# A PixArt block on one core: comparison and count of the top-16 test regrouped, two attention groups loaded a stage earlier

## The chip, the cores and the metric

One NeuronCore of a Trainium2 chip runs the whole block. The metric is the device time of one execution in microseconds (us); the time before is 1584.13 us, the median of 3 runs (1579.43 to 1588.28). The five engines are called PE (TensorE), DVE (VectorE), ACT (ScalarE), POOL (GpSimd) and SP (SyncE, which issues every DMA here).

## The reference, cut to what matters

B = 4 sequences of L = 512 rows and C = 256 channels, a context of 1601 rows, H = 16 heads of D = 16, WIN = 128, SHIFT = 64, TOPK = 16, HID = 1024, all in float32.

```
m = silu(mod) @ w_ada + b_ada            # 9 vectors of C for each sequence: shift, scale, gate x 3
h = _ln(x) * (1 + sc_msa) + sh_msa
qkv = roll(h @ w_qkv + b_qkv, -SHIFT)    # windows of 128 rows, full softmax in each window
x = x + (roll(o, SHIFT) @ w_so + b_so) * g_msa
h = _ln(x) * (1 + sc_mca) + sh_mca
scores = (h @ w_q + b_q) . (context @ w_k + b_k) / 4          # per head 512 x 1601
top_s, top_i = top_k(scores, 16); attn = softmax(top_s); o = attn @ v[top_i]
x = x + (o @ w_co + b_co) * g_mca
h = _ln(x) * (1 + sc_mlp) + sh_mlp
x = x + (silu(a) * b @ w_m2 + b_m2) * g_mlp
```

## The kernel before, in words

The kernel is one program of six blocks that follow each other. At the end of a block all engines meet; at the start of the next one SP first raises every semaphore created since the last block by one (`set_to_one`), and the engines of most blocks wait until it has then raised `s_begun`. Waits are written out by hand, as counts of semaphores (`at(n)` is n + 1).

1. **Modulation** (0 to 41 us of the trace). The weights of `w_ada` are fetched, the nine vectors are computed, and SP issues the loads of x, of the first context and of the projection weights.
2. **Projection** (41 to 208 us). For each of 4 sequences PE computes keys and values of the context (8 tiles of keys, `kc_d`; values `vc_d`) and then queries, keys and values for self-attention. Each result of 128x512 is split into three bfloat16 parts by ACT, DVE and POOL (`split_scalar`, `split_vector` with its subtraction at L393, `split_pool` at L401) and written to DRAM by SP (`qs_d`, `ks_d`, `vs_d`). At the block's end SP waits until all of it has landed (L540 to L543).
3. **Self-attention** (208 to 322 us). 64 units (4 sequences x 16 heads) are worked on in 16 groups of 4. There are 6 buffers for queries, keys and values of a group (`Q`, `K`, `V`), and all six are first filled here, by `load(g, k)` at L731 to L737: 3 DMAs a group. `scores(g)` on PE (L888) needs group g; DVE reduces the maxima (L832); POOL splits them in parts (L679 to L686); PE turns them (L895), DVE copies them into the rows below the queries (L826), PE computes the shifted scores (L909), ACT the exponentials (L872), PE the products (L926), ACT copies them out (L864) and SP stores them (`os_d`, L755). Constant rows (-1 in `K` and `KX`, 1 in `VO` and `VX`) are set by memsets of DVE and POOL in this block. Sums and inverse denominators of a sequence are fetched back (`fetch_sums`, `store_inverses`, `fetch_inverses`) and multiplied on POOL (`quotient`, L793); that of the third sequence is the last work of POOL in this block. At its end SP waits for the last stores (`s_st`).
4. **Queries** (322 to 393 us). For each sequence: output projection of self-attention, residual, layer norm, queries in three parts (`qc_d`). SP loads the keys and values of the first four units of cross-attention, and, after the stores of the third sequence, their queries (`load_queries`, 12 DMAs at L660).
5. **Cross-attention** (393 to 1371 us), the function `cross_attention()`. 64 units of one head. The scores of a unit are 4 windows of 128 rows by 1601. For each window w, ACT copies the scores from PSUM into `S` (L1276). DVE finds the 16th largest of each row: 16 instructions MAX8 over 101 elements each (`runs`, L1166, in four parts of four), and, one window behind and placed between these parts, `choice`: the 8 largest candidates (part 0, L1179), their removal (part 1, L1183), the next 8 (part 2, L1187), and in part 3 the comparison of all 129 candidates with the 16th value (L1193, one TENSOR_SCALAR a window, written as 3 x 43 into `reach`). POOL then marks the keys that lie below the 16th value, with two instructions a window over 1601 elements (`marks`, L1121 and L1125), and splits the maxima of the unit before its last window (`parts_of_maxima`). PE sums `reach` over the rows (L1352) and turns the maxima (L1356, in `maxima`); DVE adds the sums to one number (`count`, L1215) and reads it into a register (`check`); if any row had run out of candidates, the marks are made anew, otherwise `s_ok` is raised (L1228). In the order of DVE, step u works on runs of unit u + 1: window 3 of unit u is chosen in w == 0, `count(u)` comes in w == 2 after part 0, `check(u)` in w == 2 before part 2. PE's step u (13 key tiles, `shifted`, L1365 and L1368) waits for `s_ok` and for the last mark of unit u (`s_pick`); POOL's first mark of unit u waits for the last `shifted` of unit u - 2, whose marks lie in the same buffers.
6. **MLP** (1371 to 1581 us). Output projection of cross-attention, layer norm, gated MLP, stores.

Of the kernel before, what the change touches and what calls it, by code (L numbers as in the profile page):

```python
# [23 lines left out]
F32 = mybir.dt.float32  # L24
BF16 = mybir.dt.bfloat16
ALU = mybir.AluOpType
# [18 lines left out]
def build(nc, x, cond, ctx, w_ada, b_ada, w_qkv, b_qkv, w_so, b_so, w_q, b_q, w_kv, b_kv,  # L45
# [14 lines left out]
    with ExitStack() as top:  # L60
# [102 lines left out]
        wm2 = sbuf(top, "wm2", [P, HC, C])  # L163
        wco = sbuf(top, "wco", [P, KC, C])
# [5 lines left out]
        gb = sbuf(top, "gb", [P, C])  # L170
        spare = sbuf(top, "spare", [P, 3 * KC * L])
# [9 lines left out]
        s_minus = sem(top, "s_minus")  # L181

        QX = [sbuf(top, f"QX{k}", [P, L], BF16) for k in range(SLOTS)]
        early = top.enter_context(ExitStack())
        wqkv = sbuf(early, "wqkv", [P, KC, 3 * C])
        wkv = sbuf(early, "wkv", [P, KC, 2 * C])
# [8 lines left out]
        with ExitStack() as s:  # L195
            wa = sbuf(s, "wa", [P, KC, NMOD * P])
            bar = sbuf(s, "bar", [1, NMOD * P])
            condT = sbuf(s, "condT", [P, KC, B])
            sl = sbuf(s, "sl", [P, KC, B])
            rows = sbuf(s, "rows", [B, NMOD * P])  # L200
# [34 lines left out]
            def _(pool):  # L235
# [8 lines left out]
                nc.gpsimd.tensor_scalar(negbig[:, :], ident[:, :], -BIG, None, ALU.mult).then_inc(s_id, 1)  # L244

# [61 lines left out]
        def norm_buffers(s):  # L307
# [5 lines left out]
            t["xn"] = sbuf(s, "xn", [P, NT, C])  # L313
            t["hT"] = sbuf(s, "hT", [P, KC, L])
# [46 lines left out]
        def split_buffers(s, parted):  # L361
            t = {"psP": [psum(s, f"psP{k}", [P, L]) for k in range(2)],
                 "T": [sbuf(s, f"T{k}", [P, L]) for k in range(2)],
                 "R": [sbuf(s, f"R{k}", [P, L]) for k in range(2)],
                 "parted": parted}
# [119 lines left out]
        with ExitStack() as s:  # L485
            t = norm_buffers(s)
            f = split_buffers(s, s_kparted)
            bqks = sbuf(s, "bqks", [P, 2 * KC])
            cT = sbuf(s, "cT", [P, KC, NK * P])
            vhs = sbuf(s, "vhs", [P, HEADS, NT, HD])  # L490
# [3 lines left out]
            s_bs, s_z, s_v, s_vc, s_vcd, s_vsd = (  # L494
                sem(s, n) for n in ("s_bs", "s_z", "s_v", "s_vc", "s_vcd", "s_vsd"))
# [3 lines left out]
            NV = NK + NT  # L499
            gw = [min(GT * P, LC - g * GT * P) for g in range(NG)]  # L500
# [17 lines left out]
            def _(sp):  # L518
                def body(b, more):
# [4 lines left out]
                    for j in range(JC):  # L524
# [163 lines left out]
        with ExitStack() as s:  # L688
            G = 4
            NG = U // G  # L690
            LOADS = 3
            NS = 6
            GB = HEADS // G
            ROWS_AT = 2 * GB
            BIAS_AT = (ROWS_AT + 2, ROWS_AT + 3, ROWS_AT + 4, ROWS_AT + 6)
            Q = [sbuf(s, f"Q{k}", [P, G * L], BF16) for k in range(NS)]
            K = [sbuf(s, f"K{k}", [P, G * L], BF16) for k in range(NS)]
            V = [sbuf(s, f"V{k}", [P, G, NT * HD]) for k in range(NS)]
            VO = [sbuf(s, f"VO{k}", [P, G * NT, 2 * HD]) for k in range(NS)]
            W = sbuf(s, "W", [P, 2 * G, L])  # L700
            OL = [sbuf(s, f"OL{y}", [P, L]) for y in range(2)]
# [12 lines left out]
            s_ld = [sem(s, f"s_ld{k}") for k in range(NS)]  # L714
            s_st = [sem(s, f"s_st{y}") for y in range(2)]
            (s_set, s_kset, s_vone, s_vo, s_sc, s_mx, s_chain, s_mt, s_qb, s_b, s_e, s_pv, s_ol) = (
# [1036 lines left out]
```

## Time and profile before

| what | value |
|---|---|
| median of 3 runs | 1584.13 us |
| the profiled execution's own time | 1582.86 us |
| its span, first to last instruction | 1581.0 us |
| mean granted TensorE clock | 0.954 of 2.4 GHz |
| busy share of the span | PE 84%, DVE 77%, POOL 66%, ACT 64% |

The busy shares are means over blocks with different limits. The cross-attention block, from about 395 to 1371 us, is 62% of the span, so the shares within it count for more than these. Between the blocks stand stretches of some us in which no engine computes; they are read from a timeline of each engine, not from the shares.

### The profile page before, as it was taken

How to read it: one execution, taken by the hardware profiler on the slowest of the kernel's cores; microseconds unless marked ns; L12 is line 12 of the kernel's file. 1: busy time of each engine (PE TensorE's matmuls, PEld its weight loads, DVE VectorE, ACT ScalarE, POOL GpSimd, SP SyncE). 2: the span in 40 equal slices, each digit the busy share in tenths (PEclk: the TensorE clock that was granted, in tenths of full speed). 3: DMA queues.
4: the chain of work that ended last, by engine and by line, in shares of the span. 5: the costliest groups of instructions: out<-in, count | busy, mean ns of one | idle time of the engine just before them, and what ended most of it. 6: DMA issues, size and time to landing. Idle time of an engine off the chain costs nothing. (4 is left out here: it accounts for less than half of the span.)

```text
span 1581.0 us, 34467 instructions
## 1 busy us (share of the span) xinstructions
PE 1329.7 (84%) x10454; PEld 732.0 (46%) x10454; DVE 1220.7 (77%) x6059; ACT 1018.7 (64%) x1489; POOL 1042.0 (66%) x996
## 2 busy tenths in 40 slices
PE   5899947765688888888888888888888888689998
PEld 2666636542244444444444444444444444346665
DVE  1677746555899999999999999999999999433232
ACT  1233414411599998999999989999999999311111
POOL 0233434513689898889899889898899898651310
PEclk9999969977599999999999999999999999889999
DMA  6477699523212212222223322222222221122000
GB/s 188 144 238 242 213 253 250 153 73 106 81 43 59 57 47 58 58 47 61 58 48 90 89 49 62 56 50 59 52 52 62 57 48 46 52 106 80 14 14 14
DMA packets 228976, 139.47 MB, mean 88 GB/s; under 512 B 146711, under 2 KB 200093, under 8 KB 228253
## 3 DMA queue, kind: packets, MB, share of 16 engines
q1 hardware_dynamic: 228766, 137.07, 31.8%
q8 instruction: 83, 1.36, 0.4%
q14 instruction: 127, 1.04, 0.2%
HBM read 79.22 MB, written 57.81 MB: 87 GB/s over the span
## 5 line engine op out<-in xcount | busy, mean ns | idle before, releaser
L1166 DVE MAX8 cand<-S 128x8 f32<-128x101 f32 (+1 forms) x4096 | 761.0, 248 | 13.0 <-DVEq L1226 8.7
L1294 ACT ACTIVATE W<-psB 128x512 f32<-128x512 f32 (+1 forms) x832 | 467.7, 638 | 72.1 <-PE psB L1368 70.6
L1121 POOL TENSOR_SCALAR N<-S,next 128x1601 bf16<-128x1601 f32 x256 | 411.9, 1609 | 41.9 <-DVE next L1187 19.1
L1125 POOL TENSOR_SCALAR N<-N 128x1601 bf16<-128x1601 bf16 x256 | 390.9, 1527 | 49.5 <-POOL N L1121 37.5
L1276 ACT COPY S<-psS 128x1601 f32<-128x1601 f32 x256 | 389.7, 1522 | 36.4 <-PE psS L1343 25.5
L1365 PE MATMUL psB<-QX,KX 99*128 99x512 bf16 (+1 forms) x832 | 320.3, 385 | 31.9 <-POOL N L1125 24.8
L1368 PE MATMUL psB<-negbig,N 128*128 128x128 bf16 (+1 forms) x3328 | 323.2, 219 | 0.0
L1343 PE MATMUL psS<-KX,QX 96*128 96x512 bf16 (+1 forms) x1024 | 223.5, 342 | 107.6 <-ACT S L1276 96.4
L1368 PEld LDWEIGHTS psB<-negbig,N 128*128 128x128 bf16 (+1 forms) x3328 | 259.7, 99 | 99.7 <-issue 1.4
L1381 PE MATMUL psO<-W,VX 128*32 128x512 f32 x1536 | 205.3, 607 | 0.7 <-ACT W L1294 0.7
L1343 PEld LDWEIGHTS psS<-KX,QX 96*128 96x128 bf16 x1024 | 85.0, 99 | 198.2 <-ACT S L1276 119.3
L1365 PEld LDWEIGHTS psB<-QX,KX 99*128 99x128 bf16 (+1 forms) x832 | 81.3, 98 | 190.3 <-issue 102.1
L401 POOL TENSOR_TENSOR spare<-R,spare 128x512 bf16<-128x512 f32 (+1 forms) x56 | 60.3, 1077 | 108.8 <-DVE spare L395 108.8
L1678 ACT ACTIVATE SA<-psA,bm 128x512 f32<-128x512 f32 x32 | 22.0, 687 | 143.6 <-PE psU L1701 143.6
L340 POOL TENSOR_SCALAR ve<-mv 128x4 f32<-128x4 f32 x12 | 2.8, 230 | 127.8 <-DVE mv L329 127.8
L1193 DVE TENSOR_SCALAR reach<-cand,next 128x129 bf16<-128x129 f32 x256 | 84.8, 331 | 0.1
L1644 DVE SCALAR_TENSOR_TENSOR uT<-psU,bm,SA 128x512 f32<-128x512 f32 x32 | 24.0, 750 | 76.2 <-ACT SA L1678 76.2
L872 ACT ACTIVATE W<-psB 128x512 f32<-128x512 f32 x64 | 36.9, 600 | 61.5 <-PE psB L909 61.5
L448 DVE TENSOR_TENSOR tmp<-psV,gate 128x256 f32<-128x256 f32 x48 | 20.3, 423 | 68.9 <-PE psV L441 68.9
L1179 DVE MAX8 top<-cand 128x8 f32<-128x112 f32 x256 | 66.2, 259 | 0.0
L1187 DVE MAX8 next<-cand 128x8 f32<-128x112 f32 x256 | 66.1, 258 | 0.1
L1183 DVE MATCH_REPLACE8 cand<-top,cand 128x112 f32<-128x112 f32 x256 | 65.5, 256 | 0.0
(130 smaller groups left out, 1660.6 us busy)
## 6 DMA issues: line engine op xcount, KB each, us to landing
oc_d<-OL SPq DMA_DIRECT2D x64, 256.0 KB, 6.3
KX<-kc_d SPq DMA_DIRECT2D x64, 150.1 KB
kc_d<-spare SPq DMA_DIRECT2D x72, 128.0 KB, 2.0
vc_d<-vhc SPq DMA_DIRECT2D x4, 1664.0 KB, 6.9
VX<-vc_d SPq DMA_DIRECT2D x64, 104.0 KB
KX<-kc_d SPq DMA_DIRECT2D x64, 100.1 KB
cs<-in_ctx_dram SPq DMA_DIRECT2D x4, 1536.0 KB
K<-ks_d SPq DMA_DIRECT2D x16, 384.0 KB, 5.8
```

What stands on the lines that cost most here:

```text
L1121: nc.gpsimd.tensor_scalar(N[r][w][:, 0:LC], S[r][w][:, 0:LC], -1.0, next8[r][:, w, 7:8], ALU.mult, ALU.add).then_inc(s_half, 1)
L1125: nc.gpsimd.tensor_scalar(N[r][w][:, 0:LC], N[r][w][:, 0:LC], FAR, 0.0, ALU.min, ALU.max).then_inc(s_pick, 1)
L1166: run = nc.vector.max(cand[:, w, 8 * c:8 * c + 8], S[r][w][:, c * RUN:min(LC, (c + 1) * RUN)])
L1179: nc.vector.max(a, first).then_inc(s_top, 1)
L1187: nc.vector.max(b, cand2[:, :, :]).then_inc(s_top, 1)
L1193: nc.vector.tensor_scalar(reach[r][:, w, :, 0:THIRD], cand[:, w, :].rearrange("p (a b) -> p a b", a=3), b[:, 7:8], None, ALU.is_ge).then_i ...
L1276: nc.scalar.copy(S[r][w][:, 0:LC], psS[:, 0:LC]).then_inc(s_ev, 1)
L1294: nc.scalar.activation(W[0:rows[kt], slot(k, kt), :], psB[bank(k, j)][0:rows[kt], :], ACT.Exp).then_inc(s_e, 1)
L1343: mm = nc.tensor.matmul(psS[:, c:c + n], Q[k][0:KROWS, w * P:(w + 1) * P], K[k][0:KROWS, c:c + n], start=True, stop=True)
L1365: nc.tensor.matmul(psB[y][0:m, :], K[k % NS][0:CROWS, kt * P:kt * P + m], Q[k % NS][0:CROWS, :], start=True, stop=True)
L1368: mm = nc.tensor.matmul(psB[y][0:m, w * P:(w + 1) * P], N[r][w][:, kt * P:kt * P + m], negbig[:, :], start=False, stop=True, skip_group_ch ...
L1381: mm = nc.tensor.matmul(psO[c:c + 2 * HD, :], VO[k % NS][:, kt, :], W[:, slot(k, kt), :], start=(g == 0), stop=(g == NG - 1), skip_group_c ...
```

## The change

It has these parts:

- **Comparison and count.** The comparison at L1193 is no longer made for each window but after part 3 of windows 1 and 3, for two windows at once: one TENSOR_TENSOR of 128 x (2 x 129), whose second operand is the 16th value, `next8[..., 7:8]`, read from SBUF with a broadcast over 129 elements. `reach` is written as 4 rows of 130. `count` moves from after part 0 of w == 2 to after part 1, `check` from before part 2 to before part 3.
- **Two groups loaded ahead.** The buffers of self-attention are created before the first block. SP loads groups 0 and 1 in the projection block, while sequences 1 and 2 are worked on, between the store of the values of the context and those of the self-attention parts; in self-attention it begins with group 2. To make room, buffers share memory (the ada weights lie in `queries`, work buffers of the projection in `OL`, `oR`, `oU`, `wm1` and the joint `wmc`).
- **Stores awaited a stage later.** The projection block no longer ends with the wait for the stores of keys, queries and values; SP makes these waits in self-attention after it has issued its first loads. The last stores of self-attention are awaited in the queries block, before the denominators are fetched.
- **Queries loaded sooner.** `load_queries` for the first four units follows the stores of the second sequence instead of the third. `fetch_inverses` in self-attention comes before the wait for the group's output instead of after its store.
- **Constants set first.** All 20 memsets of constants are made by POOL in the modulation block. The self-attention block gets a wait of every engine on `s_begun`. PE in cross-attention no longer waits for the memsets of DVE.

```
--- before.py
+++ after.py
+        def load_group(sp, g, k):
+            for dst, src in ((K[k], ks_d), (Q[k], qs_d)):
+                sp.dma_start(dst[0:KROWS, :].rearrange("r (u l) -> r u l", l=L),
+                             src[g * G * HD:(g + 1) * G * HD, :, :].rearrange("(u d) c l -> (d c) u l", d=HD)
+                             ).then_inc(s_ld[k], 16)
+            sp.dma_start(V[k][:, :, :], vs_d[bass.ds(g * G, G), :, :].rearrange("u p n -> p u n")
+                         ).then_inc(s_ld[k], 16)
...
+                pool.wait_ge(s_id, at(4))
+                constants = ([VO[k][:, :, HD:2 * HD] for k in range(NS)] +
+                             [VX[k][:, :, HD:2 * HD] for k in range(SLOTS)])
+                for n, ap in enumerate(constants):
+                    nc.gpsimd.memset(ap, 1.0).then_inc(s_set, 1)
+                for n in range(NS + SLOTS):
+                    pool.wait_ge(s_set, at(NS + SLOTS + n))
+                    nc.gpsimd.memset((K + KX)[n][KROWS:P, :], -1.0).then_inc(s_set, 1)
+                pool.wait_ge(s_set, at(CONSTANTS))
...
+                    if 1 <= b <= AHEAD:
+                        for k in range(NPT):
+                            sp.wait_ge(f["parted"][k], at(16 * PARTS * -(-(J - k) // NPT)))
+                        sp.wait_ge(s_vsd, at(16))
+                        load_group(sp, b - 1, b - 1)
                     for j in range(JC, J):
                         split_sync_six(sp, f, b, J, j, qs_d if isq[j] else ks_d, j % KC, isq[j])
...
                 batches(sp, body)
-                for k in range(NPT):
-                    sp.wait_ge(f["parted"][k], at(16 * PARTS * B * J // NPT))
                 sp.wait_ge(s_vcd, at(16 * B))
-                sp.wait_ge(s_vsd, at(16 * B))
...
             def _(sp):
                 set_to_one(sp)
+                sp.sem_inc(s_begun, 1)
...
+                    if g % GB == 2 and g > GB:
+                        fetch_inverses(sp, b)
                     sp.wait_ge(s_ol, at(g + 1))
...
-                    if g % GB == 2 and g > GB:
-                        fetch_inverses(sp, b)
-                for k in range(NS):
-                    load(k, k)
+                for k in range(AHEAD, NS):
+                    load_group(sp, k, k)
+                sp.wait_ge(s_vsd, at(16 * B))
...
+                for k in range(NPT):
+                    sp.wait_ge(s_kparted[k], at(16 * PARTS * B * PRODUCTS // NPT))
                 groups(sp, body)
-                for y in range(2):
-                    sp.wait_ge(s_st[y], at(16 * NG // 2))
...
-                            nc.vector.tensor_scalar(reach[r][:, w, :, 0:THIRD],
-                                                    cand[:, w, :].rearrange("p (a b) -> p a b", a=3),
-                                                    b[:, 7:8], None, ALU.is_ge).then_inc(s_cmp, 1)
+                            if w % 2 == 1:
+                                two = slice(w - 1, w + 1)
+                                nc.vector.tensor_tensor(reach[r][:, two, 0:NCAND], cand[:, two, :],
+                                                        next8[r][:, two, 7:8].to_broadcast([P, 2, NCAND]),
+                                                        ALU.is_ge).then_inc(s_cmp, 2)
...
-                                if w == 2 and part == 2:
+                                if w == 2 and part == 3:
                                     check(u, k)
...
-                                if w == 2 and part == 0:
+                                if w == 2 and part == 1:
                                     count(u, k)
...
+                for y in range(2):
+                    sp.wait_ge(s_sst[y], at(16 * (U // 4) // 2))
+                sp.sem_inc(s_held, 1)
                 fetch_denominators(sp, den[:, 0, :], os_d[(B - 1) * HEADS:U, 1, 0, :])
...
-                    if b == B - 2:
+                    if b == 1:
                         for k in range(J):
                             sp.wait_ge(f["parted"][k], at(16 * PARTS))
                         for k in range(SLOTS):
```

## Rows read from the trace of the kernel before

**Rows 1.** Busy time by stretch: window; length, busy us of each engine, PE clock, DMA share, GB/s.
```profile
424.00:900.00 476.00, 416.61 (x3877) 208.04 (x3879) 459.24 (x2731) 434.56 (x609) 424.24 (x383) 1.00 0.24 58
```
**Rows 2.** Timeline of POOL, first block's end: start us, us, instruction, [idle before <-releaser].
```profile
41.82 0.31 POOL L549 MEMSET vhc<- 64x256 f32 x1 [37.66 <-SPq L538]
```
**Rows 3.** Timelines of SP, POOL and PE, projection to self-attention.
```profile
203.46 0.57 SPq L534 DMA_DIRECT2D vs_d<-vhs  x1
208.47 1.57 POOL L814 MEMSET VO<- 128x256 f32 x6 [6.55 <-POOLq L485]
210.41 0.34 SPq L733 DMA_DIRECT2D K<-ks_d  x1
216.07 1.03 PE L888 MATMUL psS<-K,Q 96*128 96x128 bf16 x8 [17.27 <-DMA V<-vs_d]
219.71 1.03 PE L888 MATMUL psS<-K,Q 96*128 96x128 bf16 x8 [1.03 <-DMA V<-vs_d]
225.81 0.63 PE L888 MATMUL psS<-K,Q 96*128 96x128 bf16 x4
```
**Rows 4.** Timelines of SP and POOL, the end of self-attention.
```profile
309.14 0.37 SPq L469 DMA_DIRECT2D rec_d<-rec  x1
313.65 1.21 SPq L476 DMA_DIRECT2D oR<-rec_d  x2
319.68 2.34 POOL L793 TENSOR_TENSOR wm<-oU,oR 128x1024 f32<-128x1024 f32 x1 [12.26 <-DMA oR<-rec_d]
```
**Rows 5.** Timelines of SP and POOL, the end of the queries block.
```profile
382.71 7.42 SPq L660 DMA_DIRECT2D QX<-qc_d  x12
390.26 2.79 SPq L408 DMA_DIRECT2D qc_d<-spare  x6
387.29 1.15 POOL L401 TENSOR_TENSOR spare<-R,spare 128x512 bf16<-128x512 f32 x1 [1.77 <-DVE spare L395]
```
**Rows 6.** Timeline of POOL in cross-attention.
```profile
908.68 0.20 POOL L679 CAST mp<-top 128x4 bf16<-128x4 f32 x1
...
909.78 1.61 POOL L1121 TENSOR_SCALAR N<-S,next 128x1601 bf16<-128x1601 f32 x1
...
913.21 1.61 POOL L1121 TENSOR_SCALAR N<-S,next 128x1601 bf16<-128x1601 f32 x1
...
928.09 1.61 POOL L1121 TENSOR_SCALAR N<-S,next 128x1601 bf16<-128x1601 f32 x1 [0.21 <-issue]
```
**Rows 7.** Timeline of DVE in cross-attention.
```profile
905.01 0.25 DVE L1187 MAX8 next<-cand 128x8 f32<-128x112 f32 x1
...
905.83 0.33 DVE L1193 TENSOR_SCALAR reach<-cand,next 128x129 bf16<-128x129 f32 x1
906.07 0.74 DVE L1166 MAX8 cand<-S 128x8 f32<-128x101 f32 x4
...
908.48 0.25 DVE L1187 MAX8 next<-cand 128x8 f32<-128x112 f32 x1
...
910.40 0.27 DVE L1215 TENSOR_REDUCE most<-psS 1x1 f32<-1x129 f32 x1
```
**Rows 8.** Timeline of PE in cross-attention: first and last matmul group of one step.
```profile
913.46 0.38 PE L1365 MATMUL psB<-QX,KX 99*65 99x512 bf16 x1 [0.89 <-ACT W L1294]
...
927.39 0.39 PE L1368 MATMUL psB<-negbig,N 128*128 128x128 bf16 x4
```
**Rows 9.** Timelines of DVE and POOL where both read SBUF, and where POOL runs alone.
```profile
347.74 0.69 DVE L393 TENSOR_TENSOR R<-T,spare 128x512 f32<-128x512 f32 x1
349.26 1.52 DVE L393 TENSOR_TENSOR R<-T,spare 128x512 f32<-128x512 f32 x1
348.98 1.27 POOL L401 TENSOR_TENSOR spare<-R,spare 128x512 bf16<-128x512 f32 x1 [3.02 <-DVE spare L395]
1357.28 1.58 POOL L129 TENSOR_TENSOR gb<-gate,brow 128x256 f32<-128x256 f32 x1
1367.33 0.73 POOL L129 TENSOR_TENSOR gb<-gate,brow 128x256 f32<-128x256 f32 x1 [0.18 <-POOL xs L133]
```

More of the change, by code:

```diff
@@ L170, in build @@
         gb = sbuf(top, "gb", [P, C])
+        OL = [sbuf(top, f"OL{y}", [P, L]) for y in range(2)]
+        s_sst = [sem(top, f"s_sst{y}") for y in range(2)]
         spare = sbuf(top, "spare", [P, 3 * KC * L])
@@ L195, in build @@
         with ExitStack() as s:
-            wa = sbuf(s, "wa", [P, KC, NMOD * P])
-            bar = sbuf(s, "bar", [1, NMOD * P])
+            wa = queries[:, 0:2 * KC * NMOD * P].bitcast(F32).rearrange("p (k n) -> p k n", k=KC)
+            bar = keys[0:1, 0:2 * NMOD * P].bitcast(F32)
             condT = sbuf(s, "condT", [P, KC, B])
             sl = sbuf(s, "sl", [P, KC, B])
-            rows = sbuf(s, "rows", [B, NMOD * P])
+            rows = keys[0:B, 2 * NMOD * P:4 * NMOD * P].bitcast(F32)
             sel = sbuf(s, "sel", [B, B, P])
@@ L358, in norm_scalar, with split_buffers @@
                                      scale=modT[:, (3 * which + 1) * KC + k, bass.ds(b, 1)]).then_inc(t["hready"], 1)
-        def split_buffers(s, parted):
+        def split_buffers(s, parted, work=None):
+            if work is None:
+                work = [sbuf(s, f"TR{k}", [P, L]) for k in range(4)]
             t = {"psP": [psum(s, f"psP{k}", [P, L]) for k in range(2)],
-                 "T": [sbuf(s, f"T{k}", [P, L]) for k in range(2)],
-                 "R": [sbuf(s, f"R{k}", [P, L]) for k in range(2)],
+                 "T": work[0:2], "R": work[2:4],
                  "parted": parted}
@@ L744, in body @@
                         sp.sem_inc(s_held, 1)
-                        load(g + NS, k)
+                        load_group(sp, g + NS, k)
                     if g % GB == 0 and g:
@@ L874, in body @@
                             drain(g - 1)
+                act.wait_ge(s_begun, 2)
                 groups(act, body)
@@ L970, in _ @@
                 product(NG - 1)
+        mid.close()
         def cross_attention():
@@ L1005, in cross_attention @@
                 W = sbuf(s, "W", [P, NW, L])
-                OL = [sbuf(s, f"OL{y}", [P, L]) for y in range(2)]
                 cand = sbuf(s, "cand", [P, NT, NCAND])
                 cand2 = sbuf(s, "cand2", [P, NCH, SEVEN])
-                reach = [sbuf(s, f"reach{r}", [P, NT, 3, THIRD + 1], BF16) for r in range(2)]
+                reach = [sbuf(s, f"reach{r}", [P, NT, NCAND + 1], BF16) for r in range(2)]
                 top8 = [sbuf(s, f"top8_{r}", [P, NT, 8]) for r in range(2)]
@@ L1351, in maxima @@
                         for w in range(NT):
-                            nc.tensor.matmul(psC, onesb[:, :], reach[r][:, w, :, 0:THIRD], start=(w == 0), stop=(w == NT - 1),
+                            nc.tensor.matmul(psC, onesb[:, :], reach[r][:, w, 0:NCAND], start=(w == 0), stop=(w == NT - 1),
                                              tile_position=(0, 32))
```

124 lines of the change are left out of this document (54 added, 70 removed).

## The prediction

> **What bounds the kernel now.** I read the page first, then the waits of each engine, then the busy time by stretch, and last the timelines of all engines around the places that the change touches. The reader should see two things.
>
> First, cross-attention is most of the time, and the busy table misleads there: in 476 us DVE is busy for 459, which looks like the bound, and POOL for 424 [rows 1]. The timeline of POOL tells otherwise. From one first mark to the next window's is 3.43 us (909.78 to 913.21): 1.61 us, a gap of 0.19 for its semaphore, 1.53 us, a gap of 0.09. Once a unit the parts of the maxima come between, 1.10 us (908.68 to 909.78). Four windows and these are 4 x 3.43 + 1.10 = 14.8 us, and that is the period of a unit: POOL never waits, it is only not "busy" in its gaps [rows 6]. A second loop is as long. PE's step begins 0.3 us after POOL's last mark of the unit (which ended 0.09 before 913.21), runs for 14.32 us (913.46 to 927.39 + 0.39), and 0.31 us after its end POOL starts the marks of the unit after next, at 928.09, this time with a gap of 0.21 instead of 0.09 [rows 6, 8]. POOL's first to last mark, 14.8 - 0.09 = 14.7, then 0.3 + 14.32 + 0.31 make 29.6 us for two units, 14.8 for one. So POOL and PE's loop both set the period. DVE has work for 4 x 3.47 us (905.01 to 908.48) and 0.3 to 0.6 for count and check, 14.2 to 14.5 us, and waits for the rest at its count [rows 7].
>
> Second, between the blocks there are stretches in which only SP and the DMAs work: 17.3 us without a matmul before self-attention [rows 3], 12.3 us of POOL's waiting at its end [rows 4], and the tail of SP before cross-attention [rows 5].
>
> **The change part by part.** All sums stand against the profiled execution, 1582.86 us with a span of 1581.0; it lies 1.3 us under the median of the runs shown.
>
> *Constants first.* 20 memsets move to POOL's time in the modulation block, where it waits for 37.7 us [rows 2]. At the length of POOL's longest instruction in rows 6, 1.6 us, they take at most 32 us, and no engine waits for POOL there: cost 0. Without that cover it would be up to 32 us. SP raises 9 more semaphores before its first DMA. In self-attention 26 semaphores took 208.47 to 210.41, 0.07 us each [rows 3], so this adds 0.6 us at the very start, where everything waits for SP.
>
> *Two groups ahead, stores awaited later.* Now SP issues its last store at 203.46 + 0.57, waits until it has landed, all engines meet (POOL goes on at 208.47), 26 semaphores follow, the first load goes out at 210.41, and PE starts at 216.07 [rows 3]. Afterwards the block ends at 204.1, engines go on at 204.2, 15 semaphores take 1.1 us, and PE can start at about 205.6, since group 0 lies there: 10.5 us sooner. Group 1 lies there too, so the 1.0 us wait at 219.71 goes: 11.4 us in sum. What is late next is group 2. Its first DMA goes out at 205.3; group 0 needed 5.7 us from issue to start (210.41 to 216.07), and until about 208.3 the queue is still busy with stores, so it lands at 211 to 213.5. PE wants it at 225.81 - 11.4 = 214.4 [rows 3]. Cover of 1 to 3 us; if the stores hold it up by one more group (3.6 us, 216.07 to 219.71) the gain falls by up to 3. I take 11.4. The six moved DMAs fall in the projection block where SP waits for POOL's splits; PE does not wait for SP there: 0 (bound: 0 to 2 us).
>
> *End of self-attention.* POOL's quotient at 319.68 is the last work. It waits for the inverses, fetched at 313.65, though their store left at 309.14 + 0.37 [rows 4]. With the fetch ahead of the group's store it goes out when that store has landed, about 312.7: 0.9 us. The wait for the last output stores, now in the next block, was not the last one, so its removal brings 0.
>
> *Queries sooner.* 12 DMAs hold SP for 7.4 us from 382.71, and the stores of the fourth sequence leave at 390.26 to 393.05, while POOL had finished its last part at 387.29 + 1.15 = 388.44 [rows 5]. With the queries loaded a sequence earlier (SP waits there), the last three stores, at 2.79/6 = 0.47 us each, end at 389.9: 3.2 us.
>
> *Comparison and count.* DVE saves: a comparison has 0.33 us and takes 0.24 of DVE's time from start to next start [rows 7], four a unit are 0.98. The subtraction over 512 elements takes 0.69 [rows 9], so between 129 and 512 elements one element costs 0.94 ns, and 258 elements take 0.45 us, 0.36 from start to start: 0.72 a unit, 0.26 saved. But this saving is on an engine that waits anyway.
>
> The new instruction reads two operands from SBUF, and POOL reads SBUF nearly without pause. What that does is seen in the queries block: the same subtraction takes 0.69 us alone and 1.52 when it starts at 349.26 inside an instruction of POOL (348.98 to 350.25). It ends 0.53 us after POOL's end, which is its own 512 elements: it was held until POOL was done [rows 9]. The Trainium skill says so as a rule (SBUF — State Buffer, section "Who interferes with whom"): a DVE instruction with two inputs in SBUF contends with a GpSimd instruction that reads SBUF, and the one that comes second is blocked until the first ends. By it each comparison is held; if the rule did not reach a broadcast operand, the cross-attention term below would be 0. The rule speaks against this part of the change, and the trace agrees with it.
>
> How long is the hold? A held comparison lets the next DVE instruction start 0.20 us after POOL's end. The windows on DVE without comparison are 3.47 - 0.24 = 3.23 us [rows 7]. From one comparison (window 1) to the next (window 3) DVE needs 0.20 + 2 x 3.23 = 6.66 us and POOL's ends come again after 2 x 3.43 = 6.86: the second comparison arrives 0.2 us before an instruction of POOL ends and is held for 0.2. From there to the first comparison of the next unit it is some 7.1 us (two windows, count and check); this comparison takes up whatever is left of DVE's slack, 0.4 to 0.7 us. So DVE, which has 13.9 to 14.25 us of work, waits at the comparisons instead of at the count, and follows POOL as before.
>
> What does POOL lose? At 1357.28 it was held by a DVE instruction of 1024 elements: 1.58 us instead of 0.73 (at 1367.33), 0.85 for a stream of about 1.07 us; the first 0.22 cost nothing [rows 9]. A stream of 258 elements is 0.27 us, so 0.05 us for each of two comparisons if both come in at the 0.09 gap, 0 at the 0.19 gap. What does PE lose? The unit is released by the check, now up to 1.2 us later in DVE's order (count now at 910.40, [rows 7]). If the first comparison waits for the first mark of a unit (1.61 us), the release comes at 1.61 + 0.20 + 6.46 + 0.40 (the second comparison) + 6.1 (a window, four fifths of one, the count) = 14.8 us after that mark began; PE's step waits until 14.7 + 0.3 anyway. That is 0 to 0.1 us on PE's loop, half of it on the period. Either way a unit costs 0.02 to 0.10 us more; times 62 units 1 to 6 us. I take 3.5.
>
> Sum: 0.6 - 11.4 - 0.9 - 3.2 + 3.5 = -11.4; 1582.86 - 11.4 = 1571.5. With the median a little over the profiled run I say **1572 us**.
>
> **The rivals.**
>
> *A. Comparisons miss their place (slower).* The fit above is close: the second comparison arrives 0.2 us before POOL's end. If DVE's way from one comparison to the next is longer by 0.2 + 0.19 us or more (a comparison of 0.8 us instead of 0.45, say, through its broadcast operand), it arrives when the next mark runs and is held for up to 1.5 us. The release then comes at 10.2 (the end of the third window's marks, 3 x 3.43 - 0.09) + 0.20 + 6.1 = 16.5 us after the first mark, and PE's loop gives (16.5 + 14.32 + 0.31) / 2 = 15.6 us a unit: +0.8 x 62 = 50 us. 1582.86 - 14.9 + 50 = 1618 us. For it: holds of 0.8 us are in the trace, and there is no slack in either loop. Against: each hold puts DVE back to an end of POOL's instruction, so the pattern mends itself.
>
> *B. The comparison is not held.* Its second operand is one number a row. Then cross-attention stays at 14.8 us a unit, bound by POOL: 1582.86 - 14.9 = 1568 us. For it: no row has this form.
>
> *C. Group 2 is late.* 3 us of the 11.4 are lost: 1575 us. For it: PE waited for data at the start of this block twice already [rows 3].
>
> *D. DVE was the bound after all.* As the 459 of 476 us say. Then its 0.26 and the 0.4 of waiting at the count come off each unit: 0.66 x 62 = 41 us, 1527 us. Against: POOL's 14.8 us have no gap to give [rows 6].
>
> **How the numbers follow.** The forecast has 0.64, A 0.10, B 0.12, C 0.11, D 0.03. The forecast's own terms are uncertain by some 5 us (cross-attention 1 to 6, group 2 up to 3, the start 1). The range 1564 to 1583 us holds the forecast, B and C and leaves A and D out. The bound of 0.5%, about what can be told from no change, lies at 1576. Faster than that: most of the forecast, all of B and D and most of C, less some for parts of which I know nothing: 0.72. Within 0.5%: 0.16. Slower: A and the unknown, 0.12.
>
> **What would show it.** Right: PE starts self-attention near 206 us with a gap before it of 7 us; the comparison with a mean of 0.6 to 1.2 us against 0.45 unheld, while DVE's waits at the count nearly vanish; the period of POOL's first marks 14.8 to 14.9 us; cross-attention starts 15 us sooner. Wrong: comparisons of 0.45 us without exception (B), a period over 15 us or POOL waiting for PE (A), a wait of PE for group 2 (C), or a period under 14.7 (D).

## The result and the profile after

| | before | after |
|---|---|---|
| median | 1580.16 us (20 runs, 1578.14 to 1588.28) | 1576.09 us (20 runs, 1572.73 to 1578.48) |
| ratio, 95% interval | | 0.9964 [0.9955, 0.9974] |
| profiled execution, its span | 1582.86 us, 1581.0 us | 1577.73 us, 1575.9 us |
| mean granted clock | 0.954 | 0.957 |

The kernel became 4.1 us faster by the medians and 5.1 us by the profiled executions; 11.4 were forecast. A later measurement of the same kernel gave 1573.09 us and 0.9942 [0.9927, 0.9958], so the gain is 4 to 8 us, each against the kernel before on the same chip.

Where it went is read from one timeline. The start of the first matmul of each block cuts each execution into six stretches; the last one ends with PE's last matmul, 4.4 us before the span does. The last three columns are kernels of the experiments below: the kernel after once more, the kernel after with the old comparison, and the same with an early table load.

| stretch, us | before | after | forecast | measured | after again | old comparison | and table load early |
|---|---|---|---|---|---|---|---|
| start to projection | 41.85 | 43.85 | +0.6 | +2.0 | 42.02 | 41.42 | 41.36 |
| projection to self-attention | 174.22 | 163.97 | -10.5 | -10.25 | 164.56 | 164.18 | 164.10 |
| self-attention to queries | 107.36 | 108.44 | -1.9 | +1.1 | 109.61 | 108.75 | 105.59 |
| queries to cross-attention | 71.82 | 65.79 | -3.2 | -6.0 | 65.19 | 66.17 | 65.67 |
| cross-attention to MLP | 979.73 | 988.24 | +3.5 | +8.5 | 987.22 | 979.58 | 980.28 |
| MLP | 201.61 | 201.22 | 0 | -0.4 | 199.42 | 199.99 | 199.61 |

Two rows hold the difference: cross-attention lost 5 us more than forecast, self-attention 3 us more. The queries row gave back 2.8 us more than forecast and hid part of that. These are the lines of after behind each row. First the boundary, timelines of SP and PE (start us, us, instruction, [idle before <-releaser]):

```profile
205.42 0.57 SPq L581 DMA_DIRECT2D vs_d<-wmc  x1
207.83 0.46 SPq L207 DMA_DIRECT2D keys<-ks_d  x1
207.82 1.03 PE L901 MATMUL psS<-keys,queries 96*128 96x128 bf16 x8 [7.05 <-SPq L762]
211.36 1.01 PE L901 MATMUL psS<-keys,queries 96*128 96x128 bf16 x8 [0.88 <-DVE mx L843]
217.44 0.63 PE L901 MATMUL psS<-keys,queries 96*128 96x128 bf16 x4
```

PE starts 2.4 us after SP's last store begins (205.42 to 207.82); before, it was 12.6 (203.46 to 216.07), and PE's idle time ahead of its first matmul fell from 17.3 to 7.05 us [rows 3]. It starts group 1 after a wait of 0.88 us for DVE's maxima; before, it had waited 1.03 us for data at the same place. So the data are there, and the wait has only changed its name: group 1 starts 3.5 us after group 0, before 3.6. Group 2 (217.44) waits for nothing.

Next ACT and PE in the first groups:

```profile
217.73 1.28 ACT L884 ACT_TABLE_LOAD   x1 [16.56 <-PE psB L920]
219.68 0.61 PE L920 MATMUL psB<-queries,keys 99*128 99x128 bf16 x4 [0.75 <-ACT W L884]
```

ACT loads the table of Exp (the table of values from which it computes the exponential) when its first shifted scores arrive, and PE now waits 0.75 us for that. The kernel before loaded it at the start of the block, 17.6 us ahead of the first exponential:

```profile
208.48 1.28 ACT L872 ACT_TABLE_LOAD   x1 [9.26 <-PEq L485]
```

Then SP and POOL at the end of self-attention, and SP, POOL and PE at the end of the queries block:

```profile
305.19 0.37 SPq L508 DMA_DIRECT2D rec_d<-rec  x1
307.08 1.21 SPq L515 DMA_DIRECT2D oR<-rec_d  x2
312.51 2.34 POOL L819 TENSOR_TENSOR wm<-oU,oR 128x1024 f32<-128x1024 f32 x1 [9.88 <-DMA oR<-rec_d]
...
361.14 7.42 SPq L704 DMA_DIRECT2D QX<-qc_d  x12
377.71 1.15 POOL L440 TENSOR_TENSOR spare<-TR,spare 128x512 bf16<-128x512 f32 x1 [1.55 <-DVE spare L434]
382.05 1.52 PE L1354 MATMUL psS<-KX,QX 96*128 96x512 bf16 x4 [7.77 <-SPq L1083]
```

The fetch of the inverses follows its store by 1.9 us instead of 4.5 [rows 4]. The queries are loaded 16.6 us ahead of POOL's last part, and PE starts 3.2 us after that part ends (378.86 to 382.05); before, it took 6.8 (388.44 to 395.25) [rows 5].

Cross-attention shows its change in the waits of PE (engine, line, for whom: us in total, times, longest):

```profile
PE psS L1354 <- ACT S L1287: 96.6, 131, 1.7
PE psB L1376 <- DVEq L1239: 25.4, 44, 2.0
PE psB L1376 <- POOL N L1134: 5.7, 11, 0.6
```

In the kernel before, the same matmuls (L1365 there) waited for POOL's last mark, 24.8 us in 54 waits, and for DVE's release 1.8 us in one. Now DVE's release comes last 44 times and POOL's mark 11 times. Call DVE's lead the time from its release of a unit to the end of POOL's last mark of that unit: its median over the 64 units was 1.26 us before and is -0.03 now. DVE's own waits at its count fell from 28.6 us in 53 waits to 10.9 in 14. One steady unit, timeline of DVE, POOL and PE:

```profile
691.94 1.22 DVE L1204 TENSOR_TENSOR reach<-cand,next 128x258 bf16<-128x258 f32 x1
...
699.54 0.47 DVE L1204 TENSOR_TENSOR reach<-cand,next 128x258 bf16<-128x258 f32 x1
...
691.28 1.61 POOL L1130 TENSOR_SCALAR N<-S,next 128x1601 bf16<-128x1601 f32 x1
...
698.13 1.61 POOL L1130 TENSOR_SCALAR N<-S,next 128x1601 bf16<-128x1601 f32 x1
...
706.18 1.61 POOL L1130 TENSOR_SCALAR N<-S,next 128x1601 bf16<-128x1601 f32 x1 [0.24 <-DVE next L1196]
706.20 0.38 PE L1376 MATMUL psB<-QX,KX 99*65 99x512 bf16 x1 [0.33 <-DVEq L1239]
```

The first comparison of a unit starts 0.66 us after POOL's mark (691.94 against 691.28) and ends 0.27 us after the mark's end (693.16 against 692.89). The second (699.54) starts 0.2 us before the mark begun at 698.13 ends at 699.74, and again ends 0.27 us after it. The one-line table of groups gives their mean: `L1204`, 128 instructions, 100.6 us, 0.786 us each.

Three units are long (counted from 0, the units 24, 32 and 56), as DVE, POOL and PE show:

```profile
740.93 0.57 DVE L1565 TENSOR_REDUCE dsum<-den 128x64 f32<-128x256 f32 x1
741.53 0.55 DVE L1569 RECIPROCAL rec<-dsum 128x64 f32<-128x64 f32 x1
...
745.18 1.17 DVE L1204 TENSOR_TENSOR reach<-cand,next 128x258 bf16<-128x258 f32 x1
752.36 0.41 PE L1376 MATMUL psB<-QX,KX 99*65 99x512 bf16 x1 [2.03 <-DVEq L1239]
767.02 1.61 POOL L1130 TENSOR_SCALAR N<-S,next 128x1601 bf16<-128x1601 f32 x1 [1.51 <-PE psB L1379]
...
873.24 0.88 PE L1354 MATMUL psS<-KX,QX 96*128 96x512 bf16 x4 [1.60 <-DMA VX<-vc_d]
889.00 1.61 POOL L1130 TENSOR_SCALAR N<-S,next 128x1601 bf16<-128x1601 f32 x1 [3.46 <-PE psB L1379]
...
1231.86 0.41 PE L1376 MATMUL psB<-QX,KX 99*65 99x512 bf16 x1 [1.96 <-DVEq L1239]
1248.13 1.61 POOL L1130 TENSOR_SCALAR N<-S,next 128x1601 bf16<-128x1601 f32 x1 [3.13 <-PE psB L1379]
```

At 740.93 DVE computes the inverses of a sequence, 1.15 us. The second comparison of the next unit comes too late to slip under the end of a mark: it starts at 745.18, inside another instruction of POOL, and is held for 1.17 us instead of 0.47. DVE's release is late, PE waits 2.03 us, and POOL waits 1.51 for PE a unit later. The same happens around 1221. A third pair of inverses, at 981 us, made no long unit: the comparison behind it was held for 1.18 us too, the next one for 0.89 instead of 1.27. At 873.24 a transfer is late by 1.6 us; in the kernel before, PE waited 0.82 us for the same one.

### The profile page after: what moved, and what is told of

It reads as the page before. It is cut to its first block and busy times, and to the rows that moved or that the text cites. A ratio compares the mean times of both kernels' runs of the same rounds, so it can differ in the third digit from the quotient of the medians.

```text
span 1575.9 us, 34337 instructions
## 1 busy us (share of the span) xinstructions
PE 1335.5 (85%) x10454; PEld 734.4 (47%) x10454; DVE 1241.5 (79%) x5929; ACT 1019.3 (65%) x1489; POOL 1046.8 (66%) x998
## 3 DMA queue, kind: packets, MB, share of 16 engines
q14 instruction: 126, 1.03, 0.2%
## 5 line engine op out<-in xcount | busy, mean ns | idle before, releaser
L1175 DVE MAX8 cand<-S 128x8 f32<-128x101 f32 (+1 forms) x4096 | 746.5, 243 | 15.9 <-DVEq L1237 9.9
L1130 POOL TENSOR_SCALAR N<-S,next 128x1601 bf16<-128x1601 f32 x256 | 413.2, 1614 | 45.0 <-DVE next L1196 17.5
L1134 POOL TENSOR_SCALAR N<-N 128x1601 bf16<-128x1601 bf16 x256 | 390.9, 1527 | 49.3 <-POOL N L1130 45.4
L1204 DVE TENSOR_TENSOR reach<-cand,next 128x258 bf16<-128x258 f32 x128 | 100.6, 786 | 0.1
L440 POOL TENSOR_TENSOR spare<-wmc,spare 128x512 bf16<-128x512 f32 (+1 forms) x24 | 25.4, 1060 | 63.7 <-DVE spare L434 63.7
L843 DVE TENSOR_REDUCE mx<-psS 128x4 f32<-128x512 f32 x64 | 41.5, 686 | 32.2 <-PE psS L901 31.9
```

The lines of the kernel that those rows point to most:

```text
L1130: nc.gpsimd.tensor_scalar(N[r][w][:, 0:LC], S[r][w][:, 0:LC], -1.0, next8[r][:, w, 7:8], ALU.mult, ALU.add).then_inc(s_half, 1)
L1134: nc.gpsimd.tensor_scalar(N[r][w][:, 0:LC], N[r][w][:, 0:LC], FAR, 0.0, ALU.min, ALU.max).then_inc(s_pick, 1)
L1175: run = nc.vector.max(cand[:, w, 8 * c:8 * c + 8], S[r][w][:, c * RUN:min(LC, (c + 1) * RUN)])
L1204: nc.vector.tensor_tensor(reach[r][:, two, 0:NCAND], cand[:, two, :], next8[r][:, two, 7:8].to_broadcast([P, 2, NCAND]), ALU.is_ge).then_i ...
```

## The experiments

Each was timed against the kernel before on its own chip. Two theories stand against each other. H: held comparisons take DVE's lead in cross-attention; DVE's release becomes the last thing that PE waits for, so each disturbance of DVE reaches the loop of PE. R: the loss is made of the clock and of late transfers that vary from kernel to kernel, whatever the comparison.

**Cross-attention as before, all else of the change kept.**

```
-  if w % 2 == 1: nc.vector.tensor_tensor(reach[r][:, two, 0:NCAND], cand[:, two, :], next8[...].to_broadcast(...), ALU.is_ge)
+  nc.vector.tensor_scalar(reach[r][:, w, :, 0:THIRD], cand[:, w, :]..., b[:, 7:8], None, ALU.is_ge)
-  count after part 1, check before part 3
+  count after part 0, check before part 2
```

> The changed kernel with the comparison (one TENSOR_SCALAR a window) and the places of count and check as before; everything else of the change stays. Theory H (the held comparisons take DVE's lead, and every disturbance of DVE then reaches PE's loop): the time between POOL's first marks goes back to 14.78 us, the long units (16.3, 18.1 and 17.9 us in the trace of the changed kernel) shrink, and all of the 13 us gained ahead of cross-attention arrive: 1567 us, ratio to the kernel before 0.992. Rival R (cross-attention lost its 9 us to late loads and to the clock, whatever the comparison): 1576 us, ratio 0.997.

Measured: 1566.83 us (1565.92 to 1568.21), ratio 0.9901 [0.9882, 0.992], span 1565.0. The stretch of cross-attention has 978.09 us, 1.6 less than before. PE's waits again name POOL:

```profile
PE psB L1375 <- POOL N L1135: 24.0, 54, 0.6
```

So the rest of the change brings 14 us by the medians, and the edit of cross-attention takes 6 to 9 of it (the kernel after had 1573.09 and 1576.09 us), 9 to 10 by the stretches.

**Old comparison, late count.** The first half of that diff alone.

> The changed kernel with only the comparison as before; count and check stay late. Theory H: the holds are gone, DVE leads by up to 5 us, the late check does not matter: 1567 us. Rival (it is the late check that costs, not the comparison): 1573 to 1576 us.

Measured: 1566.31 us (1564.63 to 1567.67), ratio 0.9897 [0.9878, 0.9917]; cross-attention 979.58 us. The late count alone costs 0 (medians) to 1.5 us (stretches). DVE's lead stays at 1.21 us with it (1.19 with the early count). The 1.5 us are unit 32, 17.7 us here and 15.9 in the kernel above: behind the late transfer this one has a stretch at half clock, that one has none.

**New comparison, early count.** The second half alone.

> The changed kernel with only count and check moved back to their earlier places; the paired comparison stays. Theory H: comparisons are still held (mean 0.7 to 0.9 us), but the unit is released some 0.8 us sooner, so the steady 0.2 us lost now and then to a late release go and the two disturbances after the inverses shrink: 1571 to 1574 us. Rival (the late check alone was the cost): 1567 us.

Measured: 1571.16 us (1566.88 to 1571.88), ratio 0.9921 [0.9903, 0.9939]; cross-attention 982.80 us. The comparisons are held as in the kernel after (mean 0.799 us against 0.786), but the release comes a quarter of a window sooner, and DVE's lead is 0.59 us:

```profile
PE psB L1376 <- POOL N L1134: 22.4, 48, 0.6
PE psB L1376 <- DVEq L1239: 8.6, 9, 1.8
```

DVE is last 9 times instead of 44. Against the kernel of the first experiment the comparison costs 4 to 5 us by itself. The late count, nearly free beside the old comparison, costs 5 more beside the new one by this stretch and that of the kernel after (988.24); the other kernels with both, 984.11 to 987.22 us, would make it 1 to 4. They are not two prices that add up: both draw on one lead of DVE.

**The cross-attention part alone, in the kernel before.**

> The kernel before with the paired comparison and the late count and check, and nothing else of the change. Theory H: 6 to 9 us slower than the kernel before, 1586 to 1589 us, ratio 1.004 to 1.006. Rival R: no difference, ratio 1.000.

Measured: 1588.95 us (1582.04 to 1591.27, 12 runs), ratio 1.0042 [1.0024, 1.006]; cross-attention 986.82 us, 7.1 more than before. The part is a loss by itself, whatever stands ahead of it.

**The table of Exp loaded early.** Into ACT's stream of self-attention, ahead of its first wait:

```
+                nc.scalar.activation(bs[1][0:1, 0:1], ones[0:1, 0:1], ACT.Exp)
                 act.wait_ge(s_begun, 2)
                 groups(act, body)
```

> The kernel after, with one Exp of a single element put ahead of ScalarE's first wait in self-attention, so that the ACT_TABLE_LOAD (1.28 us at 217.73 in the kernel after) runs in the idle stretch at the boundary. Theory H (the table load stands on the path of PE's first groups since two groups are loaded ahead): PE's wait of 0.75 us for ScalarE at 219.68 goes, cross-attention starts 0.7 to 1.2 us sooner, 1575.0 us median against the 1576.1 of the kernel after (span 1574.9 against 1575.9), ratio to the kernel before about 0.9957. Rival R (the ramp of PE's granted clock or the next releaser behind it stands in its place): the wait goes and the time stays within 0.3 us of 1576.1.

Measured: 1571.04 us (1568.21 to 1574.46), ratio 0.9951 [0.9937, 0.9964], span 1566.4. Timelines of ACT and PE:

```profile
203.59 1.28 ACT L888 ACT_TABLE_LOAD   x1 [5.30 <-PEq L524]
...
214.89 0.60 ACT L884 ACTIVATE W<-psB 128x512 f32<-128x512 f32 x1 [9.80 <-PE psB L921]
```

The load lies at the start of the block again, and the matmuls of PE from 214.18 on follow each other without the wait. But self-attention took 105.35 us instead of 108.44: 3.1 us, not the 0.75 of the wait. Group 4 starts 21.6 us after group 0 instead of 24.3, and the kernel after loses another 1.5 us in one group behind a second stretch at half clock, at 273 us. The clock explains most of it. Busy time by window of the kernel after (window, length, PE PEld DVE ACT POOL, PE clock, DMA share, GB/s), and under it of the fastest kernel below, which has the same early load:

```profile
214.00:222.00 8.00, 5.94 (x54) 5.19 (x53) 4.36 (x7) 3.56 (x5) 1.21 (x5) 0.50 1.16 223
222.00:228.50 6.50, 5.19 (x63) 4.23 (x62) 2.89 (x4) 1.19 (x2) 1.21 (x5) 0.50 1.16 242
229.00:234.00 5.00, 3.69 (x77) 3.10 (x75) 3.79 (x5) 2.65 (x5) 1.20 (x5) 1.00 1.10 248
```

```profile
212.00:220.00 8.00, 6.69 (x61) 5.99 (x59) 4.29 (x6) 2.39 (x4) 1.76 (x8) 0.50 1.16 233
220.20:226.50 6.30, 4.07 (x80) 3.48 (x80) 4.71 (x6) 2.66 (x5) 1.18 (x5) 1.00 1.15 251
```

Without the wait PE reached 2.4 GHz 14.6 us after it began (205.5 to 220.1), as in the kernel before (216.1 to 230.6); with the wait it stayed at 1.2 GHz for 21.0 us (207.8 to 228.8). By the medians the gain can't be told so finely: the ratio 0.9951 lies between the two of the kernel after, and the two measurements of the kernel after, 1576.09 and 1573.09 us, lie as far apart.

**The inverses of cross-attention cut to one column.** DVE's reduce and reciprocal at L1565 and L1569 work on one column; most of the inverses are left out.

> The kernel after, with the reduce and the reciprocal of the inverses cut to one column each, so most of the inverses are left out. Theory H (VectorE's lead in cross-attention is gone, so the 1.2 us that the inverses take after units 22, 38 and 54 push the second comparison of the next unit past its place, where GpSimd's port use holds it): the long units 24 (16.29 us) and 56 (17.9) fall back to 14.8, A0(2) to A0(63) shortens from 913.0 to 908.5 or 910, 1572 to 1573.5 us. Rival R (the long units come from late loads and from the granted clock alone): units 24 and 56 stay long by 1 us or more, 1576 us.

Measured: 1569.47 us (1568.94 to 1570.46), ratio 0.9935 [0.9922, 0.9949]; cross-attention 981.91 us, 6.3 less than after. DVE and POOL at the place where the kernel after had its first long unit:

```profile
739.04 0.14 DVE L1565 TENSOR_REDUCE dsum<-den 128x1 f32<-128x4 f32 x1
739.21 0.16 DVE L1569 RECIPROCAL rec<-dsum 128x1 f32<-128x1 f32 x1
...
742.60 0.41 DVE L1204 TENSOR_TENSOR reach<-cand,next 128x258 bf16<-128x258 f32 x1
742.65 1.75 POOL L1134 TENSOR_SCALAR N<-N 128x1601 bf16<-128x1601 bf16 x1 [0.19 <-POOL N L1130]
```

This time the comparison comes 0.05 us ahead of POOL's mark, has its own 0.41 us, and it is POOL that is held, 1.75 instead of 1.53 us. The long units 24 and 56 are gone, as H says: 4.6 us. The other 1.7 are in unit 32, 16.4 us instead of 18.1; the late transfer is there (PE waits 1.35 us), the half clock behind it is not. For that unit R is right: it took 17.6 to 17.9 us in the six kernels with the old comparison and the late count too, all with half clock behind the transfer, and 15.8 and 15.9 in the two with the old comparison and the early count.

**Old comparison and early table load together**, the candidate for the best kernel.

> The kernel after with the comparison of the kernel before (and the count still late), plus the early table load. Theory H: 0.7 to 1.2 us under the 1566.3 of the same kernel without it, 1565.3 us, ratio 0.990. Rival R (no gain from the table load): 1566.3.

Measured: 1563.6 us (1561.46 to 1565.52, 4 runs), ratio 0.9897 [0.9882, 0.9913], span 1561.0. In the profile self-attention has 105.41 us against 108.75 without the early load. The ratio is the same as without it, 0.9897: the runs' medians don't show a gain, only the stretches do.

**The same comparison, no groups ahead**, without the early table load: `AHEAD = 0`.

> The kernel after with the comparison of the kernel before and with no group loaded ahead (the first loads of self-attention stand behind the block boundary again; stores are still awaited a stage later). Theory H (the 10.25 us at this boundary are two separate gains, about 4.5 for the store's wait and 5.7 for the loads ahead): self-attention starts 5.0 to 6.0 us later than with two groups ahead, at 213 to 214 us, and some 0.5 to 1 of it comes back at the table load: 1571.5 us, ratio 0.993 to 0.995. Rival R (what is lost at the start of self-attention comes back later at its first groups, whose data are then not waited for twice): 1567 to 1568.

Measured: 1572.45 us (1572.24 to 1575.17), ratio 0.9954 [0.9941, 0.9968]. Projection to self-attention took 170.37 us; with two groups ahead it is 164.18, before 174.22. So of the 10 us at this boundary 6.2 are the groups ahead, and 3.9 the rest of it: the store no longer awaited and fewer semaphores. PE's line shows what the groups ahead remove:

```profile
214.51 1.01 PE L901 MATMUL psS<-keys,queries 96*128 96x128 bf16 x8 [13.45 <-DMA V<-vs_d]
```

None of it came back in self-attention (108.54 against 108.75 us). ACT in this kernel:

```profile
225.50 1.28 ACT L884 ACT_TABLE_LOAD   x1 [24.04 <-PE psB L920]
```

Here PE's idle stretch of 13.45 us is back, ACT stands idle for 24.04 us, and still the table load waits for the first shifted scores, and PE for the load, 0.75 us. So it isn't the groups ahead that moved the load onto the path, as the expectations above take it. What the change does to ACT at this place is the new wait on `s_begun` at the start of its block. The trace of the kernel after has ACT's wait for the scores (L883, at 217.69) as an instruction of its own ahead of the load; the kernel before, with that one wait only, has none there, and the early load stands ahead of both waits. No run leaves out the wait on `s_begun` alone.

**Inverses fetched late.** Old comparison, early table load, and in self-attention:

```
-                    if g % GB == 2 and g > GB:
-                        fetch_inverses(sp, b)
                     sp.wait_ge(s_ol, at(g + 1))
                     ...
                         store_inverses(sp, b)
+                    if g % GB == 2 and g > GB:
+                        fetch_inverses(sp, b)
```

> The kernel with the comparison of before and the early table load, here with the inverses of self-attention fetched after the group's output store again, as in the kernel before. Theory H (the fetch waited behind the store's wait for the group's last output, and the store of the inverses had landed 1.9 us after its issue): the fetch goes out 2.6 us later at the end of self-attention, the quotient too, 2 to 3 us slower than the same kernel with the fetch ahead, in this call 1566 us against 1563.6. Rival R (the 3.2 us between the fetch and the queries block come from elsewhere, as from the clock or from the stores awaited later): within 0.7 us of it.

Measured: 1567.98 us (1566.14 to 1571.47), ratio 0.9914 [0.99, 0.9928]; 5.2 us over the reference below, where 2 to 3 were expected. SP here, and under it SP of the reference:

```profile
305.14 0.37 SPq L508 DMA_DIRECT2D rec_d<-rec  x1
309.65 1.21 SPq L515 DMA_DIRECT2D oR<-rec_d  x2
```

```profile
299.97 0.37 SPq L508 DMA_DIRECT2D rec_d<-rec  x1
301.85 1.21 SPq L515 DMA_DIRECT2D oR<-rec_d  x2
```

From store to fetch it is 4.5 us against 1.9, and from the last group of self-attention's products to the next block 12.6 against 9.4 us: 3.2 us for the place of the fetch, 2.6 of them until it goes out and 0.6 in a shorter time from there to POOL's quotient. The other 2.7 us of its self-attention (111.51 against 105.59 us in all) lie at 250 to 263 us, where PE waited 1.7 us for DVE's maxima and then ran at half clock for 6.8 us. Whether the place of the fetch does that too was not tried.

**Queries loaded late.** Old comparison, early table load, `if b == B - 2` instead of `if b == 1`.

> The kernel with the comparison of before and the early table load, here with the loads of the first queries of cross-attention behind the third batch of the queries block again, as in the kernel before. Theory H (these twelve loads keep SP for 7.4 us in which the last batch's parts are not stored): the time from the queries block to the first scores of cross-attention returns from 20.3 to 24.4 us, the kernel is 4 us slower than with the early loads, 1567.6 against 1563.6 us. Rival R (the delay is caught up while the first units of cross-attention run): less than 1.5 us slower.

Measured: 1568.05 us (1565.57 to 1571.2), ratio 0.9918 [0.9904, 0.9932]; 5.2 us over the reference by the medians. The stretch from queries to cross-attention took 68.88 us against 65.67, 3.2 us, and PE's wait before cross-attention grew; PE in the reference, and here:

```profile
376.72 1.52 PE L1354 MATMUL psS<-KX,QX 96*128 96x512 bf16 x4 [7.77 <-SPq L1085]
```

```profile
379.83 1.46 PE L1354 MATMUL psS<-KX,QX 96*128 96x512 bf16 x3 [11.51 <-SPq L1085]
```

Nothing was caught up later (980.18 against 980.28 us), so the rival of this experiment falls. The profiled execution is the fastest of its six; what the medians have above 3.2 us is open.

**The reference: old comparison, late count, early table load.**

> The kernel with the comparison of before, the count late and the early table load once more, as the measure of the two above and against the kernel after on the same chip: 1563.6 us, ratio 0.990.

Measured: 1562.81 us (1562.38 to 1564.76), ratio 0.9886 [0.9872, 0.9901], the fastest kernel of this study.

**The kernel after again.**

> The kernel after once more, on the same chip as the three others: 1576 us, ratio 0.9965; theory H puts 12 us between it and the kernel without its comparison and with the early table load, 9 or so from cross-attention and 2.5 to 4 from the table load.

Measured: 1573.09 us (1569.81 to 1575.18), ratio 0.9942 [0.9927, 0.9958]. On one chip 10.3 us lie between it and the reference; their spans, 1572.5 and 1561.0, differ by 11.5, of which the table gives 6.9 to cross-attention, 4.0 to self-attention and 0.7 to the start.

## Why the prediction was right and wrong, by its steps

The number, 1572, was 4 us too low, and the range 1564 to 1583 held the time. That says little, as the range ends where the kernel before stands (1582.86). The gain, 0.4% (0.6% in the second measurement), lies about where the case with a chance of 0.16 meets the one with 0.72. The kernel before also measured 1580.16 in 20 runs where three had given 1584.13, but the sum was made against the profiled execution and misses by itself: 11.4 forecast, 5.1 measured. (Its boundary terms, 10.5 and 1.0, make 11.5.)

*Start, +0.6.* Measured +2.0, and it says nothing. Eleven other profiled kernels with the same first block took between 40.8 and 44.2 us to the first matmul of projection, and the two that have the first block of before 41.1 and 41.9. A single pair of profiles can't carry a term of 0.6.

*Boundary, 10.5 at the start of PE.* 10.25. The range for group 2 was not needed (rival C fell: 217.44 has no wait). By the kernel without groups ahead 6.2 of it are the groups, 3.9 the rest.

*Group 1, 1.0 more.* Failed. The wait for data at 219.71 hid a wait for DVE's maxima of about the same length [rows 3]. The prediction asked what is late next only for the transfers, not for the engine that the same matmul also waits for.

*Table load and clock: a term that was left out.* The change gives every engine a wait on `s_begun` in self-attention, and the prediction counted only SP's semaphores for it. ACT's table load lay ahead of its first wait in the kernel before (208.48) and lies behind it afterwards. The cause is argued from the order of ACT's instructions; the kernel without groups ahead shows that the removed idle stretch is not the cause. The cost is about 3 us in the profiles (105.35 to 106.09 us in four kernels with an early load and the early fetch, 108.44 to 109.61 in the seven that load it late), of which 0.75 is the wait. The Trainium skill gives the load alone 1283 ns (ScalarE: Activation LUTs, section "What ACT_TABLE_LOAD costs"); the rows agree with 1.28 us. From PE's first scores to its last product self-attention took 98.8 us before, 103.1 after and 99.8 to 100.2 with the early load and the early fetch. So the row's +1.1 is a loss of 4.3 up to the last product, most of it this term, and a gain of 3.2 behind it.

*End of self-attention, -0.9.* Mechanism right, size off: 3.2 (8.6 us from PE's last product to the next block before, 5.4 after). The prediction let the store of the inverses land about 3.2 us after it was issued (309.51 to 312.7), so that only 0.9 of the 4.5 us gap would go; the fetch followed after 1.5 (305.56 to 307.08). The removed wait for the last output stores brought nothing, as forecast: with the fetch late again the end takes 8.6 us.

*Queries sooner, -3.2.* Right in mechanism and size: 3.2 between the kernel with the queries loaded late and the reference. The stretch shrank by 6.0; the kernel with the cross-attention part alone has 70.06 us there against 71.82, so some 1.8 of the 6.0 come without any edit to it. What the last 1 us is stays open.

*Cross-attention, +3.5.* The step that failed by most: +8.5 (+7.5 in the second profile, +7.1 with the part alone). What it said of one steady unit held: comparisons held until POOL's instruction ends (mean 0.786 us, 0.6 to 1.2 named), the second one 0.2 us before that end, POOL itself hardly held (its first marks 413.2 us in all against 411.9). The Trainium skill's rule (SBUF — State Buffer, "Who interferes with whom") that of the two the later one is blocked until the first is done is seen from both sides, at 699.54 for DVE and at 742.65, in the kernel with one column, for POOL. There POOL took 0.22 us longer, though the comparison still had 0.36 us to go. The median distance of POOL's first marks went from 14.78 to 14.83 us, and what the units but the long ones took above 14.77 us, summed, from 2.2 to 4.1: 1.9 us, within the 1 to 6. The missing 7 us are three units: 24 with 16.3 us, 32 with 18.1, 56 with 17.9, where before only 32 stood out with 15.8. The prediction multiplied a steady unit by 62. It had the mechanism of units 24 and 56 under rival A, a second comparison that misses its place by 0.2 us, and set it against all units or none; it happened at two of the three places where DVE has something else to do for 1.15 us. The 2.4 us of unit 32 are the clock behind a late transfer, and most of them are there with the old comparison and the late count too. It saw that the release had moved to 14.8 against a need of 15.0, and priced that as 0 to 0.1; with a lead of 1.26 us gone to zero, what matters is how often something takes 1 us.

*Rivals.* A did not happen as a state, but at two units. B (not held) and D (DVE the bound, 1527 us) fell by the comparison's 0.786 us and by the period.

## What to carry to other kernels

When an edit makes an engine wait elsewhere instead of more, compute the lead with which it released the others before and after, and look through the whole loop for what it does only sometimes (sums, inverses, late loads): a lead of zero turns each of these into time. When a wait is put at the start of an engine's block, look in the trace for what the engine did there ahead of its first wait, a table load above all: here it moved onto the path, while the idle stretch that had covered it was still long enough. And before taking a removed wait as gained, find the second releaser of the same instruction.

## What the runs showed of the hardware

A short wait of PE can cost more than itself. Window by window, the kernel after shows the granted clock fall right behind the late load at 873.24 (window, length, busy time of each engine, PE clock, DMA share, GB/s):

```profile
865.00:873.50 8.50, 6.44 (x68) 3.02 (x66) 8.44 (x47) 6.31 (x11) 7.62 (x9) 1.00 0.42 109
874.00:877.00 3.00, 3.00 (x16) 0.76 (x15) 3.00 (x20) 1.99 (x2) 2.71 (x3) 0.50 0.00 0
878.00:884.00 6.00, 4.62 (x40) 2.43 (x42) 5.62 (x34) 5.92 (x9) 5.24 (x7) 1.00 0.38 70
```

and again behind the wait of 1.96 us at 1231.86. Such dips to 1.2 GHz lasted 3.4 us each and seem to have made a unit of 16.3 us (24) one of 17.9 (56). The kernel with the early table load had neither of them in cross-attention though it has the new comparison, and there the stretch took 984.11 us instead of 988.24; its two long units are 16.3 us both. What decides whether such a wait is followed by a dip stays open, and its size alone does not: behind the late transfer waits of 0.90 and 1.10 us had a dip (the cross-attention part alone; the old comparison with the late count), a wait of 1.35 us (the inverses cut to one column) had none.

A comparison with a broadcast second operand of one number a row is held by POOL like one with two full operands. Unheld it took 0.41 us for 258 elements; held it ended 0.27 us after POOL's instruction.
